# Second attention with routing: five groups of tiles instead of eight, and their steps behind the next tile's maxima

## The diff under test

The 16 tiles are routed in five groups (5, 4, 3, 2 and 2 tiles) instead of eight (3, 3, 3, 2, 1, 1, 2, 1). Of the old groups the first two (t1 of 3 and 6, under the bound of 9) were counted one iteration later than they were chosen; the bound is now 12, and again it is the first two (t1 of 5 and 9). The scatters of a group are spread over iterations by fours of tiles instead of threes. VectorE issues the next tile's `masked_scores` ahead of the routing steps of an iteration, where it stood behind them. The filler products ahead of the expert stage are 32 instead of 29.

```diff
@@ -59,16 +59,16 @@
     DUE = [max(UNIT_AT[(IC - 2, n)], UNIT_AT[(IC - 1, n % 2)]) + 1 for n in range(NG)]
     NX = 2 * B * S // P + E - 1
     NXT, NY = 5, 3
-    KEEP_X, KEEP_H, KEEP_E = (7, 8), (12, 20), 29
+    KEEP_X, KEEP_H, KEEP_E = (7, 8), (12, 20), 32
     CHUNKS = ((0, 4), (4, 8), (8, 12), (12, 14), (14, 16))
     CAP = NT
     TT = 136
     TROWS = 68
-    GROUPS = ((0, 3), (3, 6), (6, 9), (9, 11), (11, 12), (12, 13), (13, 15), (15, 16))
+    GROUPS = ((0, 5), (5, 9), (9, 12), (12, 14), (14, 16))
     BATCHES = ((0, 1), (1, 2), (2, 4), (4, 8), (8, 16), (16, NX))
 
 
-    SUM_AT = [t1 + 4 if t1 < 9 else t1 + 3 for _, t1 in GROUPS]
+    SUM_AT = [t1 + 4 if t1 < 12 else t1 + 3 for _, t1 in GROUPS]
     RANK_AT = [a + 1 for a in SUM_AT]
     GROUP_OF = [next(g for g, (a, b) in enumerate(GROUPS) if a <= t < b) for t in range(NT)]
     BATCH_OF = [next(g for g, (a, b) in enumerate(BATCHES) if a <= k < b) for k in range(NX)]
@@ -681,7 +681,7 @@
                     rstd(4, t, t + 1, 1e-5, rs3_ready)
                 for t in range(NT):
                     t0, t1 = GROUPS[GROUP_OF[t]]
-                    if it == RANK_AT[GROUP_OF[t]] + (t - t0) // 3 and t > t0:
+                    if it == RANK_AT[GROUP_OF[t]] + (t - t0) // 4 and t > t0:
                         put(t)
 
             def token(k):
@@ -1891,6 +1891,8 @@
                     out = oT[:, u].rearrange("p c n -> p (c n)")
                     link(V.reciprocal(out, PS[6][:, D:2 * D]))
                     V.tensor_tensor(out, PS[6][:, 0:D], out, ALU.mult).then_inc(o1_ready, 1)
+                if 0 < it + 1 < NT:
+                    masked_scores(it + 1)
                 for g, (t0, t1) in enumerate(GROUPS):
                     if it == RANK_AT[g]:
                         slots(g)
@@ -1902,8 +1904,6 @@
                         if it == SUM_AT[g]:
                             mark_best(g)
                             sum_choices(g)
-                if 0 < it + 1 < NT:
-                    masked_scores(it + 1)
                 t = it - 1
                 if 0 <= t < NT:
 
```

## The computation

```python
def _L1_xattn_ref(query, key, value, mask, ...):        # 16 heads of 16, 64 keys
    scores = einsum('bhqd,bhkd->bhqk', q, k) / sqrt(DK)
    scores = where(mask == 0, -inf, scores)
    x = einsum('bhqk,bhkd->bhqd', softmax(scores), v)
    return einsum('bsd,ed->bse', merge(x), wo) + bo

def _L1_ffn_ref(x, gate_w, w1, b1, w2, b2, ln_g, ln_b): # E, K, D = 8, 2, 256
    scores = xt @ gate_w
    ew, ei = top_k(scores, 2); ew = softmax(ew)
    wE = sum(ew * (ei == expert))
    h = gelu(xt @ w1[e] + b1[e]);  o = h @ w2[e] + b2[e]
    return sum over e of wE[e] * layernorm(xt + o, ln_g[e], ln_b[e])

x = x + tanh(g_xattn[1]) * _L1_xattn_ref(_layernorm(x), ctx, ctx, mask, ...)
x = x + tanh(g_ffn[1]) * _L1_ffn_ref(_layernorm(x), ...)
```

## The kernel as it stood

| | |
|---|---|
| time, median of 3 | 567.67 us (567.49 to 569.53) |
| profiled execution | 568.97 us, span 566.9 us |
| busy share: PE, DVE, ACT, POOL | 74%, 77%, 64%, 59% |
| chain that ended last, by engine | DVE 51%, PE 16%, issue 10%, POOL 9%, ACT 7% |
| second attention with routing, 268 to 378 us: DVE busy | 98.7 of 110 us |

### Profiler output for the unedited kernel

How to read it: one execution, slowest core, us unless ns; L and a number is a source line. 1 busy time by engine, 2 the same in 40 slices (tenths; PEclk the granted TensorE clock), 3 DMA queues, 4 the chain that set the end, 5 groups by cost and what they waited for, 6 DMA issues and landing times.

```text
span 566.9 us, 11608 instructions
## 1 busy us (share of the span) xinstructions
PE 421.7 (74%) x2952; PEld 331.1 (58%) x2952; DVE 434.9 (77%) x2033; ACT 365.5 (64%) x1056; POOL 331.9 (59%) x571
## 2 busy tenths in 40 slices
PE   3576575576852898678998888628999999999900
PEld 2354354454541333357887777415999999999800
DVE  6899999999987389866889998880556665566626
ACT  3675688676762698726998775323777777777600
POOL 7377767777764153554323665563477777777530
PEclk9996587767665899978999998758999999999965
DMA  9950110100000000019920000001132222222139
GB/s 244 238 144 19 44 37 20 38 20 20 1 1 1 1 0 2 0 37 369 384 76 21 21 21 21 20 12 39 40 77 76 67 76 66 77 75 72 51 127 345
DMA packets 49807, 42.50 MB, mean 75 GB/s; under 512 B 29288, under 2 KB 43280, under 8 KB 49360
## 3 DMA queue, kind: packets, MB, share of 16 engines
q1 hardware_dynamic: 44256, 29.40, 17.7%
q0 software_dynamic: 4768, 10.28, 5.8%
q10 hardware_dynamic: 720, 2.10, 0.9%
HBM read 32.07 MB, written 9.70 MB: 74 GB/s over the span
## 4 chain that ended last, share of the span: by engine, by line
DVE 51%; PE 16%; issue 10%; POOL 9%; ACT 7%; DVEq 3%; DMA 3%; SPq 0%; POOLq 0%; ACTq 0%
PE bank L721 13%; DVE R L1469 7%; DVE EPB L1475 6%; POOL rsx L706 4%; DVE wT L1964 3%; DVE oT L1892 3%; DVE o_t L1953 3%; DVE st L1977 2%; DVEq L1951 2%; ACT R L1306 2%; DMA WR<-result 2%; POOL rsx L705 2%; DVE tmp L1972 2%; PE bank L1019 2%; DVE EPB L1507 2%
## 5 line engine op out<-in xcount | busy, mean ns | idle before, releaser
L721 PEld LDWEIGHTS bank<-xT,EPB 128*128 128x128 f32 x624 | 75.6, 192 | 3.5 <-issue 1.5
L721 PE MATMUL bank<-xT,EPB 128*128 128x128 f32 x624 | 76.1, 275 | 1.1 <-ACT xT L1403 1.1
L721 PE MATMUL bank<-R,K 128*128 x312 | 73.6, 379 | 0.0
L721 PEld LDWEIGHTS bank<-R,K 128*128 128x128 f32 x312 | 56.3, 190 | 6.1
L1964 DVE SCALAR_TENSOR_TENSOR wT<-tmp,mvx,R 128x256 f32<-128x256 f32 x39 | 19.7, 506 | 43.9 <-POOL rsx L706 43.9
L1469 DVE MAX8 R<-EPB 128x8 f32<-128x32 f32 x512 | 51.9, 176 | 1.5 <-ACT EPB L1146 1.4
L714 POOL DMA_INDIRECT wT<-tokens,tab x39 | 41.5, 1064 | 15.7 <-DMA tab<-slot_table 8.3
L486 POOL TENSOR_SCALAR rs<-mv 128x1 f32<-128x1 f32 (+1 forms) x68 | 16.3, 240 | 54.8 <-DVE mv L1430 29.2
L699 POOL DMA_INDIRECT result<-wT,tab x39 | 40.2, 1030 | 12.2 <-issue 10.6
L1400 ACT ACTIVATE EPB<-WR 128x1024 f32 x39 | 42.0, 1078 | 6.5 <-DVE tile_r L1941 6.2
L487 POOL TENSOR_TENSOR rs<-rs,minus_half 128x1 f32<-128x1 f32 (+1 forms) x68 | 41.7, 613 | 5.7
(11 more groups left out here) (273 smaller groups left out, 1264.5 us busy)
## 6 DMA issues: line engine op xcount, KB each, us to landing
WR<-in_fside_Bx8xSxS_dram SPq DMA_DIRECT2D x16, 256.0 KB, 2.9
WR<-in_L_ffn_w_dram SPq DMA_DIRECT2D x2, 2048.0 KB, 12.3
R<-in_L_ffn_w_dram SPq DMA_DIRECT2D x2, 2048.0 KB, 21.8
X<-in_x_dram SPq DMA_DIRECT2D x4, 512.0 KB, 5.6
tokens<-XN SPq DMA_DIRECT2D x16, 128.0 KB
WR<-result SPq DMA_DIRECT2D x3, 512.0 KB, 7.2
WR<-result ACTq DMA_DIRECT2D x3, 512.0 KB, 7.6
out_dram<-X SPq DMA_DIRECT2D x3, 512.0 KB, 6.3
```

Source lines behind the costliest of these rows:

```text
L721: return nc.tensor.matmul(out, lhsT, rhs, start=start, stop=stop)
```

## Timing with the edit

The edit cost 1.2% of the run time.

The kernel after takes 574.42 us (573.68 to 575.01), the kernel before in the same session 567.70 us: ratio 1.0115, 95% interval 1.009 to 1.014. It is slower by 1.15%, outside the predicted range of 565.3 to 571.6 us.

What follows compares the result with a forecast made beforehand. VectorE was taken to set the pace where the change acts; its 7.5 us saving and 1.9 us early gain were mostly given back to later GpSimd scatters, the gather 1 to 2 us later: 569.0 us, range 565.3 to 571.6.

Steps and rivals of the forecast that it cites:

- the one on the order: Ahead of the routing steps: maxima and subtraction issued there feed ScalarE earlier; no size given.
- A second term: Ahead of the experts: VectorE's earlier tile table only makes TensorE idle longer; three more fillers, 0.8 us, should fit.
- a gather reckoned 1.9 us later: At the first gather: it starts at 390 us, not 388.1, 4.96 us behind the last scatter; slower by 1 to 2 us.
- Two iterations fall back to TensorE's pace: At the first routing step, moved from iteration 6 to 8: two iterations return to 6.0 us, 1.9 us won.
- Three groups fewer spare VectorE about 7.5 us: In VectorE's routing: three groups' fixed instructions go, estimated at 2.5 us a group.
- Four tiles' scatters delay the deviation of tile 10 to near 338 us: On GpSimd from near 325 us: 10.1 us of scatters go first; tile 12's reciprocal stays near 341, gain mostly given back.
- The second group's addresses at about 353 us: On GpSimd: 22 scatters (27.7 us) and three deviations (3.5 us) follow, busy until about 385 against 383.1 us.
- The rival named in the prediction: ScalarE's slack absorbs the late deviation, second group at 350, GpSimd ends near 381.5: 565.5 us; faster by over 0.5%: chance 0.2.

## Review

### Why the prediction was wrong

The main cause of the measured outcome, +6.7 us: with large groups, the step that computes a group's table addresses was put behind the next tile's maxima and subtraction, so that GpSimd's long run of scatters started 4.8 us later than with the old order. The old order with the new five groups took 567.96 us against 568.20 of before; the new order with the old eight groups took 568.23; both together 574.42. Moving only the addresses and weights ahead of the maxima again brought the second group's addresses from 69.5 to 64.7 us, counted from the reciprocal that begins iteration 5, just where the whole old order has them, and the first gather from 106.4 to 102.3 us (before: 101.9); the time fell to 571.04 us. Of the 4.8 us, 1.9 are the order in iteration 14 and 1.5 the order in iteration 10; the remaining 1.4 us are TensorE at half clock in iteration 13 of the kernel after (granted clock 0.50 between 342 and 344 us), and it is not shown whether the change put that dip there. Behind the gather an expert start at half clock adds 1.4 us in the profile; with 46 fillers instead of 32 it was gone and the kernel took 572.09 us.

The step of the prediction that failed is the one on the order: it counted the maxima placed earlier as a help to ScalarE and set no cost against it for the addresses behind them. A second term failed beside it, that a longer wait of TensorE ahead of the experts costs nothing. Of the 5.4 us between the forecast of 569.0 us and the result, 1.9 us is a gather later than forecast, 1.4 us the expert start, 0.6 us that the forecast turned a gather reckoned 1.9 us later into only 1.3 us of time, and 1.5 us is in the medians and not in the two profiles.

Point by point:

- Two iterations fall back to TensorE's pace, 1.9 us won: right. They last 5.99 us each instead of 6.94 and 6.97.
- Three groups fewer spare VectorE about 7.5 us: near. Its busy time fell by 6.3 us, and none of it reached the end. Even with the old order, where nothing else was lost, the gather came at 101.84 us against 101.91: GpSimd's unbroken run of scatters ended at 96.9 us, counted from the same reciprocal, where the last scatter of before ended at 97.0.
- Four tiles' scatters delay the deviation of tile 10 to near 338 us, and tile 12's reciprocal comes near 341 us: right, 338.1 and 340.9. ScalarE takes its instructions in program order and stood 4.3 us at that normalisation, with the copy for the values of tile 12 behind it. The page "PSUM — Partial Sum Buffer" of the Trainium skill, section "Engine vs sequencer instructions", calls the queues of ScalarE, VectorE and GpSimd strictly first in, first out; the trace agrees, with this wait and 22.0 us of such waits between 318 and 372 us.
- The maxima placed earlier feed ScalarE earlier: it was counted as a help, and this is the step that failed. Going by the two profiles with the new groups, what the move gives ScalarE is lost since ScalarE waits for GpSimd (3.59 us ahead of tile 9 after, 1.41 with the old order), and what it takes from GpSimd is not gained back. In iteration 14 the addresses came 5.3 us behind their reciprocal instead of 3.4, in iteration 10 5.3 instead of 3.9; the latter pushed scatters, deviations, ScalarE and so the reciprocals of iterations 12 and 13 by 1.1 and 1.5 us. That of iteration 14 came 2.9 us late. The last 1.4 us of this are TensorE's clock: its work for tile 14's scores began 1.1 us behind the reciprocal of iteration 13, as with the old order, but the 8 products of queries and keys took 1.93 us instead of 1.04, and VectorE stood 1.2 us at their maxima.
- The second group's addresses at about 353 us: too early by 2.0 (354.97). From there the forecast nearly holds: 22 scatters and three deviations take 31.6 us (31.2 forecast), the last scatter ended at 386.8 instead of 385, and the gather started 5.07 us behind it (4.96 forecast), at 391.9 instead of 390.
- VectorE's earlier tile table makes TensorE idle longer, and this costs nothing: wrong. The table did not come earlier (the fillers began at 383.27 us, before at 383.17); TensorE idled because the gather was late, and the first 16 products took 3.43 us instead of 2.02. On this the page "TensorE: Matmul & The Clock Gate" of the Trainium skill, section "Why this matters for your kernels", advises against idle gaps between bursts of products, since the clock drops behind them; the trace agrees, with a granted clock of 0.66 between 396 and 401 us, behind a gap of 3.19 us; but a gap of 2.58 us, in the kernel with the old order, had the full clock behind it.

The rival named in the prediction, that ScalarE has the slack to absorb the late deviation, did not happen; the waits were four times those of before. That the spread of the scatters by fours was the cause was tested and is a part at most: by twos the addresses come 2.7 us earlier (part of it the clock in iteration 13 again), but the kernel took 573.46 us, since the expert stage then started at half clock; with 42 fillers as well it took 570.43. What keeps the kernel with the addresses ahead at 571.04 us rather than 568 is, by its profile, the clock: 6.7 us for the first 32 products instead of 4.0. That was not tried with more fillers, so for this kernel it is read from rows and not shown by a run.

### What to carry to other kernels

When a slow serial engine works off what a fast one prepares, look at when its burst starts and how much is left from there. Here late preparation cost next to nothing while the slow engine had gaps, and a start 4.8 us later became a gather 4.5 us later once it had none. Grouping spares fixed costs on the preparing engine and takes away just those gaps, so test grouping and order together and apart. Behind a wait that got longer, look at what the waiting engine's first work then costs. And before a difference between two profiles is put down to waits, compare TensorE's granted clock in the same stretch.

### What the runs showed of the hardware

The length of TensorE's idle gap did not by itself tell the clock behind it. With the old order and the new groups the first tiles ran at the 2.4 GHz level behind 2.58 us of idle time, 2.02 us for 16 products. With the scatters spread by twos, behind 2.25 us, two tiles ran at 3.76 us, the granted clock 0.50 between 393 and 398 us; with 42 fillers as well, behind 1.21 us, the first still took 3.57 us. With 46 fillers, behind 0.27 us, it took 2.02. The fillers ahead differ too: 32 of them took 8.81 us in the first of these cases (granted clock 0.57 between 379 and 384 us, 1.00 between 384 and 389) and 9.38 in the second (0.53 between 380 and 385, 1.00 between 385 and 390), so the engine came out of its earlier idle time at the slow level for a longer or shorter part of them. What decides was not measured here.

The clock also fell in the midst of the second attention. In each of the eight profiles it is 1.00 until 55 us behind the reciprocal of iteration 5. In four of them (before, after, the new order with the old groups, and 46 fillers) it lies at the 1.2 GHz level from about 56 to 60 us, in iteration 13, and again from about 73 to 76. In three (the old order with the new groups, the addresses ahead, and the spread by twos) it does so once, from about 69 to 73 us, and in the spread by twos with 42 fillers from about 62 to 69, with the same code up to there as the spread alone. In the kernel after it fell in a gap of 1.19 us of TensorE, and the dip added 1.4 us to the chain of waits.
